# Scattered token rows carry exponentials and expert numbers instead of sixteen combined weights

### What is the reference?

```python
g = jnp.einsum('bth,eh->bte', t, gate_w) + gate_b
top_vals, top_idx = jax.lax.top_k(g, K)                 # K = 4 of E = 16
route_w = jax.nn.softmax(top_vals, axis=-1)
onehot = jax.nn.one_hot(idx_flat, E, dtype=t_flat.dtype)
comb = jnp.einsum('nke,nk->ne', onehot, w_flat)
h = jnp.einsum('nh,ech->nec', t_flat, mlp1_w) + mlp1_b
a = swiglu(h)
y = jnp.einsum('nec,ehc->neh', a, mlp2_w) + mlp2_b      # mlp2_b is b2 below
out_flat = jnp.einsum('neh,ne->nh', y, comb)
return x + out_flat.reshape(B, T, H)
```

### What was edited?

The packet carries the four exponentials of a token, its expert numbers and one reciprocal of their sum, in place of sixteen combined weights; a row is 208 numbers long, not 212. The exponentials and the expert numbers are written straight into the packet. The token stage no longer makes the combined weights, turns them, multiplies them with b2 or adds that product to the base; the base is stored as it comes from the normalisation. b2 is loaded once, broadcast to all 128 partitions. In the routed stage ScalarE no longer copies a row's weight; VectorE compares the four expert numbers with the slot's expert and sums the matching exponential into `row_w`, adds b2 of the expert to the second layer's output divided by ALPHA, and multiplies by `row_w` and by the reciprocal. VectorE reads the expert of the slot into a register for it.

The diff, cut to its core (the rest removes the waits and buffers of what is gone):

```diff
@@ -36,8 +36,9 @@
 REGION = TOKENS + P
 SPARE = EXPERTS * REGION
 SLOTS = TOKENS * TOPK // P + EXPERTS - 1
-ROW = 212
-W_AT, ID_AT = DIM, DIM + EXPERTS
+ROW = 208
+WEIGHTS_AT, EXPERTS_AT = DIM, DIM + TOPK
+SHARE_AT, ID_AT = EXPERTS_AT + 8, EXPERTS_AT + 9
 
 EARLY, EARLY_TILES = 6, 10
 FINAL = SLOTS - EARLY
...
@@ -142,7 +143,7 @@
         wgate_sb = sb("wgate_sb", [HALF + 1, 2, EXPERTS])
-        b2_sb = sb("b2_sb", [EXPERTS, DIM])
+        b2_bc = sb("b2_bc", [P, EXPERTS, DIM])
         b1_sb = sb("b1_sb", [2 * ICH * EXPERTS, P])
         btok_bc = sb("btok_bc", [P, DIM])
         nscale_bc, normed = sb("nscale_bc", [P, DIM]), sb("normed", [P, DIM])
...
@@ -401,7 +392,7 @@
                 sp.dma_start(w2_sb[:, bass.ds(e, 1)], w2[:, bass.ds(e, 1)]).then_inc(experts_in, 16)
 
             def store_base(t):
-                wait(sp, s["base_full"], t + 1)
+                wait(sp, s["base_ready"], t + 1)
                 sp.dma_start(out[bass.ds(t * P, P), :], base[:, bass.ds(t, 1), :].rearrange("p a d -> p (a d)")
                              ).then_inc(base_out, 16)
 
...
@@ -422,6 +413,8 @@
                     load_expert(t0 + (u - 1))
                     store_base(t0 + (u - 8))
             load_expert(TILES - 1)
+            sp.dma_start(b2_bc[:].rearrange("p e d -> p (e d)"), b2.rearrange("(a e) d -> a (e d)", a=1).to_broadcast([P, EXPERTS * DIM])
+                         ).then_inc(b2_in, 16)
 
             sp.wait_ge(setup_pool, 3)
             sp.dma_start(out[TOKENS:TOKENS + P, :], zero_row[:, 0:DIM]).then_inc(dump_out, 16)
...
@@ -489,10 +482,6 @@
                 if t == EARLY_TILES:
                     mm(ps_full, ones_bf[:], chosen_before[:], start=True, stop=True).then_inc(early_counted, 1)
 
-            def turn_weights(t):
-                pe.wait_ge(s["comb_ready"], t + 1)
-                turn(turned_weights_of(t), packet[t % PACKETS][:, W_AT:W_AT + EXPERTS], ident).then_inc(s["comb_turned"], 1)
-
             def qk_product(t):
                 pe.wait_ge(s["xnT_ready"], t + 1)
                 mm(ps_qk, xnT[0:HALF, 0, :], wqkv_sb[0:HALF, 0, 0:2 * DIM], start=True, stop=False)
...
@@ -525,11 +514,6 @@
                 pe.wait_ge(s["tT_ready"], t + 1)
                 mm(ps_g, tT[0:HALF, 0, :], wgate_sb[0:HALF, 0, :], start=True, stop=False)
                 mm(ps_g, tT[:, 1, :], wgate_sb[:, 1, :], start=False, stop=True).then_inc(s["gated"], 1)
-
-            def experts_bias(t):
-
-                pe.wait_ge(s["combT_ready"], t + 1)
-                mm(bias_of(t), combT[:], b2_sb[:], start=True, stop=True).then_inc(s["b2_done"], 1)
 
             def values(t, buf):
...
-                        first_layer(1, 1, False)
-                    experts_bias(tile(6))
+                if tile(6) == TILES - 1:
+                    first_end(0, 0)
+                    bank_free(("top_i_ready", TILES))
+                    first_layer(1, 1, False)
                 if tile(1) is not None:
                     bank_free(("v_ready", seen(1, 1)), ("h1_ready", seen(4)))
                     v_product(tile(1))
...
@@ -871,11 +828,6 @@
             def turned_rows(j, buf):
                 act.wait_ge(r["rows_turned"], j + 1)
                 copy(rT[buf % 2][:], ps_rT[buf % 2]).then_inc(r["rT_ready"], 1)
-
-            def note_weight(j, buf, expert):
-                wait(act, r["y_out_ready"], j - NX + 1)
-                nc.scalar.activation(row_w[:, buf:buf + 1], rows[buf][:, bass.ds(expert + W_AT, 1)], ACT.Copy,
-                                     scale=1.0 / ALPHA).then_inc(r["noted"], 1)
 
             def expert_of(j):
                 return act.value_load(table_i[0:1, 0, bass.ds(j, 1)], min_val=0, max_val=EXPERTS - 1)
...
@@ -963,8 +907,10 @@
                 if tile(5) is not None:
                     t = tile(5)
                     act.wait_ge(s["top_d_ready"], t + 1)
-                    wait(act, s["top_w_ready"], t)
-                    nc.scalar.activation(top_e[:], top_d[:], ACT.Exp, accum_out=esum[:]).then_inc(s["top_e_ready"], 1)
+                    wait(act, s["share_ready"], t)
+                    wait(act, s["t_row_ready"], t + 1)
+                    nc.scalar.activation(packet[t % PACKETS][:, WEIGHTS_AT:WEIGHTS_AT + TOPK], top_d[:], ACT.Exp,
+                                         accum_out=esum[:]).then_inc(s["top_e_ready"], 1)
                 if n == TILES + 3:
                     turned_early(0)
                 if n == TILES + 4:
...
@@ -1167,7 +1110,8 @@
             def top_index(t):
                 dve.wait_ge(s["top_v_ready"], t + 1)
                 alone(dve)
-                V.max_index(top_i[:], top_v[:], ps_g).then_inc(s["top_i_ready"], 1)
+                dve.wait_ge(s["t_row_ready"], t + 1)
+                V.max_index(experts_of(t), top_v[:], ps_g).then_inc(s["top_i_ready"], 1)
                 wait(dve, s["top_e_ready"], t)
                 V.tensor_scalar(top_d[:], top_v[:, 0:TOPK], top_v[:, 0:1], None, ALU.subtract
                                 ).then_inc(s["top_d_ready"], 1)
@@ -1176,31 +1120,17 @@
             def mark_experts(t):
                 dve.wait_ge(s["top_i_ready"], t + 1)
                 V.tensor_tensor(onehot[:], const("expert").unsqueeze(1).to_broadcast(pke),
-                                top_i[:, 0:TOPK].unsqueeze(2).to_broadcast(pke), ALU.is_equal
+                                experts_of(t)[:, 0:TOPK].unsqueeze(2).to_broadcast(pke), ALU.is_equal
                                 ).then_inc(s["onehot_ready"], 1)
 
             def choose_experts(t):
                 dve.wait_ge(s["top_e_ready"], t + 1)
-                V.reciprocal(einv[:], esum[:]).then_inc(s["einv_ready"], 1)
+                V.reciprocal(packet[t % PACKETS][:, SHARE_AT:SHARE_AT + 1], esum[:]).then_inc(s["share_ready"], 1)
                 dve.wait_ge(s["onehot_ready"], t + 1)
                 wait(dve, s["ranked"], t)
                 with nc.allow_low_precision("counts of zero or one are exact"):
                     V.tensor_reduce(chosen[:], onehot[:].rearrange("p k e -> p e k"), AX_X, ALU.add
                                     ).then_inc(s["chosen_ready"], 1)
-
-            def top_weights(t):
-                dve.wait_ge(s["einv_ready"], t + 1)
-                V.tensor_scalar(top_w[:], top_e[:], einv[:], None, ALU.mult).then_inc(s["top_w_ready"], 1)
-
-            def weigh_experts(t):
-                dve.wait_ge(s["top_w_ready"], t + 1)
-                V.tensor_tensor(onehot_w[:], onehot[:], top_w[:].unsqueeze(2).to_broadcast(pke), ALU.mult
-                                ).then_inc(s["onehot_w_ready"], 1)
-
-            def combine(t):
-                dve.wait_ge(s["onehot_w_ready"], t + 1)
-                V.tensor_reduce(packet[t % PACKETS][:, W_AT:W_AT + EXPERTS], onehot_w[:].rearrange("p k e -> p e k"), AX_X, ALU.add
-                                ).then_inc(s["comb_ready"], 1)
 
             def note_token(t):
                 V.tensor_copy(packet[t % PACKETS][:, ID_AT:ID_AT + 1].bitcast(I32), token_i[:, t:t + 1]
@@ -1226,12 +1156,6 @@
                 wait(dve, scattered[buf], rows_out(t, buf))
                 with nc.allow_low_precision("row numbers are whole"):
                     V.tensor_reduce(row_i[buf][:], onehot_r[:], AX_X, ALU.add).then_inc(s["row_i_ready"], 1)
-
-            def add_bias(t):
-                dve.wait_ge(s["b2_done"], t + 1)
-                dve.wait_ge(s["base_ready"], t + 1)
-                bt = base[:, bass.ds(t, 1), :].rearrange("p a d -> p (a d)")
-                V.tensor_tensor(bt, bt, bias_of(t), ALU.add).then_inc(s["base_full"], 1)
 
             def linear(j, buf):
                 b = buf % 2
@@ -1253,15 +1177,27 @@
                 V.scalar_tensor_tensor(act_sb[buf % 4].rearrange("p c t -> p (c t)"), gate_act[b], SILU_LIMIT, lin[b],
                                        ALU.min, ALU.mult).then_inc(r["act_ready"], 1)
 
-            def weigh(j, buf):
+            def expert_of(j):
+                return dve.value_load(table_i[0:1, 0, bass.ds(j, 1)], min_val=0, max_val=EXPERTS - 1)
+
+            def weigh(j, buf, expert):
+                dve.wait_ge(rows_in[buf], 16 * (j // NX + 1) if isinstance(j, int) else (j - buf) * (16 // NX) + 16)
+                wait(dve, r["y_out_ready"], j)
+                V.scalar_tensor_tensor(of_row[:], rows[buf][:, EXPERTS_AT:EXPERTS_AT + TOPK].bitcast(U32),
+                                       const("expert")[:, bass.ds(expert, 1)], rows[buf][:, WEIGHTS_AT:WEIGHTS_AT + TOPK],
+                                       ALU.is_equal, ALU.mult, accum_out=row_w[:]).then_inc(r["row_w_ready"], 1)
                 dve.wait_ge(r["experts_done"], j + 1)
                 wait(dve, added[buf % ADDS], owed_to(j - NY, buf))
-                dve.wait_ge(r["noted"], j + 1)
+                V.scalar_tensor_tensor(y_biased[:], ps_yo[buf % 2], 1.0 / ALPHA,
+                                       b2_bc[:, bass.ds(expert, 1), :].rearrange("p a d -> p (a d)"), ALU.mult, ALU.add
```

(78 more changed lines are left out.)

32 lines of the change are left out of this document (removed).

### What did one profiled run look like?

The page is one execution under the profiler, slowest core; times in us unless marked ns, Lnnn a source line. Parts: engine busy times, 40 slices in busy tenths (PEclk is TensorE's granted clock), DMA queues, the critical chain, the costliest instruction groups (busy, mean ns, idle before and its releaser), DMA issues.

```text
span 471.8 us, 14569 instructions
## 1 busy us (share of the span) xinstructions
PE 431.3 (91%) x3878; PEld 383.1 (81%) x3879; DVE 294.2 (62%) x1018; ACT 313.1 (66%) x816; POOL 245.5 (52%) x290
## 2 busy tenths in 40 slices
PE   4888899999999678899999999999999999999990
PEld 4666677787767467789999999999999999999990
DVE  1546889888989965854555555655555555555560
ACT  1247877887788865557667766766676677667740
POOL 2223476778677667453323365645443535443553
PEclk9989999999999955999999999999999999999997
DMA  8984657766683134254333434443443334333323
GB/s 213 263 197 133 182 163 207 190 196 182 208 258 121 50 94 135 74 110 79 59 53 52 69 59 68 70 70 55 59 70 62 54 53 73 64 40 36 35 27 33
DMA packets 41722, 49.73 MB, mean 105 GB/s; under 512 B 6387, under 2 KB 32995, under 8 KB 41668
## 3 DMA queue, kind: packets, MB, share of 16 engines
q1 hardware_dynamic: 27028, 33.93, 27.7%
q0 software_dynamic: 14640, 15.16, 19.8%
HBM read 30.83 MB, written 18.23 MB: 104 GB/s over the span
## 4 chain that ended last, share of the span: by engine, by line
PE 68%; DVE 13%; issue 8%; POOL 4%; ACT 3%; DMA 2%; POOLq 1%; DVEq 0%; ACTq 0%; SPq 0%
PE bank L566 24%; PE bank L600 15%; PE bank L576 13%; PE bank L473 4%; PE bank L551 3%; PE bank L479 2%; PE bank L498 2%; POOL routed_rows L1486 1%; PE bank L499 1%; ACT p_spread L821 1%; PE bank L542 1%; DMA wtok_sb<-w_tok 1%; DVE stats L1147 1%; POOL p_pair L1522 1%; DVE h L1142 1%
## 5 line engine op out<-in xcount | busy, mean ns | idle before, releaser
L566 PE MATMUL bank<-rT,w_now 128*128 128x128 f32 x912 | 120.0, 282 | 2.0 <-ACT rT L821 2.0
L566 PEld LDWEIGHTS bank<-rT,w_now 128*128 128x128 f32 x912 | 110.7, 193 | 7.8 <-ACT rT L821 2.7
L859 ACT ACTIVATE k_spread<-bank,w_now 128x128 f32<-128x128 f32 x231 | 68.1, 372 | 57.2 <-PE bank L576 57.2
L1574 POOL DMA_INDIRECT out_rows<-x_sb,row_to x40 | 63.8, 1595 | 75.6 <-DVE x_sb L1263 32.3
L821 ACT ACTIVATE w_now<-w_sb 128x1158 f32 x77 | 89.9, 1170 | 14.0 <-ACT k_spread L859 6.4
L1240 DVE TENSOR_TENSOR v_sb<-bank,w_now 128x384 f32<-128x384 f32 x77 | 42.9, 557 | 77.3 <-PE bank L576 58.7
L600 PE MATMUL bank<-w_sb,p_spread 128*128 x474 | 84.5, 327 | 0.4 <-DVE x_sb L1263 0.3
L1486 POOL DMA_INDIRECT routed_rows<-packet,row_i x64 | 64.1, 1002 | 28.6 <-issue 13.7
L600 PEld LDWEIGHTS bank<-w_sb,p_spread 128*128 128x128 f32 x474 | 76.0, 190 | 1.4 <-issue 1.2
L1253 DVE SCALAR_TENSOR_TENSOR p_spread<-k_spread,v_sb 128x384 f32<-128x384 f32 x79 | 44.3, 561 | 33.8 <-ACT k_spread L859 30.3
L576 PE MATMUL bank<-rT,w_now 64*128 64x128 f32 x912 | 61.6, 281 | 0.0
(11 more groups left out here) (239 smaller groups left out, 652.6 us busy)
## 6 DMA issues: line engine op xcount, KB each, us to landing
x_sb<-patches SPq DMA_DIRECT2D x16, 384.0 KB, 3.9
w_sb<-w SPq DMA_DIRECT2D x32, 192.0 KB
w_sb<-w SPq DMA_DIRECT2D x16, 288.0 KB
w_sb<-w SPq DMA_DIRECT2D x64, 48.0 KB
wtok_sb<-routed_rows SPq DMA_DIRECT2D x25, 106.0 KB, 2.0
out_rows<-h SPq DMA_DIRECT2D x16, 96.0 KB
routed_rows<-zero_row SPq DMA_DIRECT2D x13, 106.0 KB
x_sb<-routed_rows SPq DMA_DIRECT2D x10, 106.0 KB, 2.3
```

The source lines that it names most:

```text
L566: last = mm(dst[:, c * P:(c + 1) * P], w[:, a:a + P], t[:, part, :], start=(start and c == 0), stop=(not start and c == ICH - 1))
L859: last = nc.scalar.activation(gate_act[b][:, a:a + P], ps_glu[b][:, a:a + P], ACT.Silu, bias=weights_of(j, buf)[:, GLU_B + c:GLU_B + c + 1 ...
L1574: G.indirect_dma_start(out=out, out_offset=bass.IndirectOffsetOnAxis(ap=row_to[:, b % NY:b % NY + 1].bitcast(U32), axis=0), in_=y_out[b % ...
```

### How fast was the old version?

| | value |
|---|---|
| median of three runs | 474.77 us (472.79 to 475.01) |
| span of the profiled execution | 471.8 us |
| TensorE busy | 431.3 us, 91% |
| VectorE busy | 294.2 us, 62% |
| ScalarE busy | 313.1 us, 66% |
| GpSimd busy | 245.5 us, 52% |
| TensorE busy from 120 to 180 us | 51.28 us, granted clock 0.87 |
| TensorE busy from 300 to 360 us | 60.00 us, granted clock 1.00 |
| VectorE busy from 120 to 180 us | 49.29 us |
| read from and written to DRAM | 30.83 MB, 18.23 MB |

### What did the forecast say?

It took VectorE and TensorE as the token stage's busiest engines and TensorE as the routed stage's limit. Ten token steps gave 6 us and the drain about 2, so 8 us saved: 467.0 us, range 462.5 to 471.5.

### Did it help?

Slower: a run takes 5.1% more time than it did.

The changed kernel took 498.98 us (median of 4 runs, 498.09 to 499.77), the kernel before in the same comparison 474.89 us: a ratio of 1.0513, 95% interval 1.0472 to 1.0554. The change costs 24 us, so the kernel got slower where 467.0 us was forecast.

What follows compares the result with a forecast made beforehand.

Steps and rivals of the forecast that it cites:

- The token stage gets 8 us shorter: First 200 us of the kernel: 0.6 us off each of ten full steps, 6 us, and about 2 us in the drain.
- a step of 9.6 us: Token stage: length of one step, about 9.6 us, read between two occurrences of the residual add on VectorE.
- Each slot gains about 0.6 us, VectorE has 1.5 us idle, TensorE's pace stays: Routed stage: selection, bias operation and register loads add about 0.6 us per 3.4 us slot, fitting VectorE's 1.5 us idle.
- two register loads for each pair: Routed stage, VectorE: listed among the additions making about 0.6 us a slot, with no size of their own.
- The way to the other side: Routed stage: longer weighing with register loads delays activations, 0.35 us on each of 36 pairs, 12 us, 479 us; slower 0.04.
- The last slot's weighing costs up to 0.5 us: End of the routed stage: last slot's weighing and hand-over to the final adds get up to 0.5 us longer.
- The load of the broadcast bias falls where DMA engines are half idle: DMA: the 1.6 MB load of the broadcast bias falls where the DMA engines are half idle.

### Why was the prediction wrong?

The main cause: in each pair of slots VectorE gained 1.45 us of weighing and 1.24 us of register loads at the end of a ring of waits through VectorE and ScalarE that had only about 2 us of slack, so the ring, at 7.47 us, took over from TensorE's 6.80 us as the pace of the routed stage. That cost 21 us. With the same work but the two loads moved to where VectorE waits for ScalarE anyway, the kernel took 477.05 us against 498.98, and 474.1 us for the kernel before. A second, smaller cause is a stall of about 3 us at each of the two backward branches of VectorE's loop, 7.2 us with the lower clock of TensorE that followed.

Point by point:

- *The token stage gets 8 us shorter.* The direction was right and the size too large. The forecast read a step of 9.6 us from one distance; the mean was 9.4, and it went to 9.2 us, not down by the 0.6 us forecast. The operations left out were priced at 1.08 us on VectorE and about 1 us on TensorE, but the busy time of a step fell by 0.70 and 0.49 us only, and 0.59 of VectorE's 0.70 us came back as a longer wait for TensorE's query and key product (0.59 us a step before, 1.18 after): the step is paced by a chain through several engines, in which the removed operations stood only in part. At the sixth pair the changed kernel was 4.4 us ahead. Over five executions with the changed token stage and three with the old one, the same point came at 225.0 and 229.2 us in the mean, 4.2 us apart. With the weighing cut to two operations, which leaves out the selection and the bias, and the loads kept, the whole kernel took 467.71 us, 6.3 us less than before. There was thus a gain to be had, smaller than the 8 us of the forecast. That this time lies near the predicted 467.0 us bears out nothing of the forecast, since it leaves out the work that was to be free.
- *Each slot gains about 0.6 us, VectorE has 1.5 us idle, TensorE's pace stays.* This is the step that failed, in two ways. The weighing's size was nearly right: 1.45 us a pair, 0.7 a slot, where 0.6 was forecast (selection 0.22 and its accumulator read 0.08, bias 0.36, and waits between dependent operations). But "two register loads for each pair" were named and given no price; they took 1.24 us of a pair's time in the trace, with VectorE standing still. And the idle time was taken as an average over the stage, 3 us a pair, where much of it lay elsewhere: a part of VectorE's idle time (0.9 us) is the wait of the second product for ScalarE, and ScalarE's work in turn starts from VectorE's own first linear part. What can be added behind the product is only what VectorE idles there, about 1.5 us, and the slack of the way from the linear part to the second product, 3.94 us before and 3.44 us in the changed kernel, since before ScalarE's weight copy there came 0.2 us later, behind its last activation, and its row copy waited 0.2 us for TensorE. Additions of 2.69 us came out at 0.67 us a pair.
- Each alone is free, which the runs show: with the loads left out and all operations of the weighing kept, ordinary pairs of 6.80 us (474.07 us for the kernel); with the loads and the short weighing, 6.80 us (467.71 us); both in the original order, 7.47 us (498.98 us); both with the loads moved, 6.80 us (477.05 us).
- *The way to the other side: VectorE holds up the activations, 0.35 us on each of 36 pairs, 479 us.* The mechanism was named, and it is the one that came, but its size was half (0.67 us on most pairs, 21 us over 34 pairs; and 36 times 0.35 us is 12.6, not 12), and the chance of 0.04 was far too low for something that hung on an unpriced item.
- *(Not foreseen.)* The branch. VectorE's backward branches took 0.02 us before and 2.97 us in the changed kernel, 6.5 us in all, plus 0.7 us of TensorE's lower clock behind one of them. With the loop written out, which also spares the arithmetic on the slot number, the kernel took 485.15 us, 14 us less. The Trainium skill (Runtime: NRT & Kernel Launch, section Instruction fetch mechanics) says that each engine's instruction buffer is filled in sequence and that a taken branch to a target outside it waits for a fetch by DMA. The traces agree: in each of the six gaps (three kernels, two branches each) an 8,192-byte packet of an instruction queue starts 1.2 to 2.0 us after the branch, before VectorE goes on. In the kernels with the loop but no gap the second taken branch has none near it: none starts from 292.9 to 390.1 us in the kernel before, nor from 294.8 to 391.2 where twelve small memsets for each pair were added to its loop. What decides whether the loop is fetched again stays open. It isn't the length of the body alone, as bodies of 188, 258 and 285 recorded instructions had no gap and those of 267 and 362 had; where the body lies in the program may be part of it, which wasn't tried.
- *The last slot's weighing costs up to 0.5 us.* It was 0.5 us. *The load of the broadcast bias falls where DMA engines are half idle.* It took 9.0 us from issue to landing, and no wait in the trace is put down to it.

### What carries over to other kernels?

Idle time of an engine can be spent only where it lies in the order: follow one period of the loop from engine to engine, add up the ring, and compare it with the pace-setter's, before calling an addition free. Price every register load, about 0.7 us here with its arithmetic and checks and with the engine standing still, and put it where the engine waits for another one anyway. Where a loop's body changes, look at the instruction behind its backward branch in the trace.

### What was not expected of the hardware?

- A register load on VectorE held the sequencer for 304 ns in the median (297 to 378 ns in the changed kernel, but for one of 555), and with the address arithmetic and bounds checks around it for 0.6 to 0.75 us in the loop; no engine's busy time shows it, only the gap ahead of the next instruction.
- A taken backward branch cost 0.02 to 0.05 us in four kernels and 2.97 to 3.91 us in three, on VectorE alone; ScalarE's loop, with its branches in the same places, went on after 0.2 us in all of them. In each of the long gaps, and across none of the short ones at the second branch, a packet of an instruction queue starts.
- After 3.5 us of idle time at the branch TensorE's granted clock fell to the lower level and 24 matmuls of 64 rows took 2.93 us instead of 1.6.
